# Last half tile of a streamed matrix loaded by SyncE and ScalarE, two late tiles applied on ScalarE

### What is the reference?

```python
# x: (8192, 64), adj: (8192, 8192), W: (64, 64), b: (64), all float32
h = x @ W
out = layernorm(x + adj @ h + b, axis=-1)   # eps 1e-5, no scale or offset
```

### Which lines change?

Of tile 63 GpSimd loads only the first 1024 columns of each quadrant, as one lot instead of 512, 512, 512, 256 and 256. The last 1024 columns come as two lots of 512, each by four plain transfers: quadrants 0 and 1 by SyncE, 2 and 3 by ScalarE, once the second piece of the first lot has landed. VectorE transposes them in four steps of 256 columns, and TensorE waits for each step. Tiles 60 and 61 are applied by an activation on ScalarE, with a shift from GpSimd, instead of on VectorE; tile 62's moments are taken behind the last transposition.

```diff
--- before.py
+++ after.py
@@ -39,8 +39,14 @@
     EPS = 1e-5
     LAST = BLOCKS - 1
 
-    LOTS = {TILES - 2: (1024, 1024), TILES - 1: (512, 512, 512, 256, 256)}
+
+
+    LOTS = {TILES - 2: (1024, 1024), TILES - 1: (1024,)}
+    TAIL, TAIL_LOTS = 512, 2
     END = TILES - len(LOTS)
+    TAIL_AT = QUAD - TAIL * TAIL_LOTS
+
+    TAIL_FROM = 1
     PAIRS = (TILES - 2 * TPB) // 2
     PAIRED = 2 * PAIRS
     TURN = 1024
@@ -48,7 +54,7 @@
     STEPS = 3
     MAGIC = 0x5F3759DF - (1 << 31)
     assert XP == 2 * SQ and CHUNKS == XP and SPT * QUAD >= XP * F
-    assert all(sum(widths) == QUAD for widths in LOTS.values())
+    assert sum(LOTS[TILES - 2]) == QUAD and sum(LOTS[TILES - 1]) == TAIL_AT
 
     ctx = ExitStack()
     with ctx:
@@ -90,6 +96,9 @@
         late_moments = sb("late_moments", [P, TPB, 2])
         late_var = sb("late_var", [P, TPB])
         late_rstd = sb("late_rstd", [P, TPB])
+        late_scaled = sb("late_scaled", [P, POOLED])
+        late_shift = sb("late_shift", [P, POOLED])
+        minus_one = sb("minus_one", [P, POOLED])
 
         acc = [pb(f"acc{i}", [P, ROWS]) for i in range(2)]
         rows_ps = [pb(f"rows_ps{i}", [P, TPB, F]) for i in range(2)]
@@ -106,6 +115,7 @@
         part_landed = [[sem(f"part_landed{i}_{s}") for s in range(SPT)] for i in range(RING)]
         lot_landed = {(n, k): [sem(f"lot_landed{n}_{k}_{s}") for s in range(SPT)]
                       for n, widths in LOTS.items() for k in range(len(widths))}
+        tail_landed = [sem(f"tail_landed{k}") for k in range(TAIL_LOTS)]
         part_turned = sem("part_turned")
         lot_turned = sem("lot_turned")
         tile_done = sem("tile_done")
@@ -127,6 +137,9 @@
         late_moments_ready = sem("late_moments_ready")
         late_var_ready = sem("late_var_ready")
         late_rstd_ready = sem("late_rstd_ready")
+        late_scaled_ready = sem("late_scaled_ready")
+        late_shift_ready = sem("late_shift_ready")
+        late_applied = sem("late_applied")
         root_ready = sem("root_ready")
         late_normed_ready = sem("late_normed_ready")
         last_stored = sem("last_stored")
@@ -136,20 +149,37 @@
         out_v = out.rearrange("(b p t) k -> b p t k", b=BLOCKS, t=TPB)
         out_tile = out.rearrange("(b t p) k -> b t p k", b=BLOCKS, t=TPB)[LAST]
 
+        adj_last = adj[(TILES - 1) * P:TILES * P, :].rearrange("(s q) (a w) -> a q s w", q=SQ, a=NQ)
+
+        def columns(n, at, width):
+
+            place = ring[:, n % RING, :, :].rearrange("p s w -> p (s w)")
+            return place[:, at * SPT:(at + width) * SPT].rearrange("p (s w) -> p s w", s=SPT)
+
         def lots(n):
 
-
-            place = ring[:, n % RING, :, :].rearrange("p s w -> p (s w)")
             at = 0
             for k, width in enumerate(LOTS[n]):
-                yield k, at, width, place[:, at * SPT:(at + width) * SPT].rearrange("p (s w) -> p s w", s=SPT)
+                yield k, at, width, columns(n, at, width)
                 at += width
+
+        def load_tail(eng, quadrants):
+
+            eng.wait_ge(lot_landed[TILES - 1, 0][TAIL_FROM], 16)
+            for k in range(TAIL_LOTS):
+                at = TAIL_AT + k * TAIL
+                for a in quadrants:
+                    eng.dma_start(columns(TILES - 1, at, TAIL)[a * SQ:(a + 1) * SQ, :, :],
+                                  adj_last[a, :, :, at:at + TAIL]).then_inc(tail_landed[k], 16)
+
 
 
         lot_turns = {}
         for n, widths in LOTS.items():
             for k, width in enumerate(widths):
                 lot_turns[n, k] = max(lot_turns.values(), default=0) + SPT * width // TURN
+        TURNS = max(lot_turns.values())
+        SLICE = TURN // SPT
 
         def spills(i):
 
@@ -165,10 +195,15 @@
         def _(sp):
             sp.dma_start(x_sb, x.rearrange("(p m) k -> p m k", m=XP)).then_inc(x_landed, 16)
             for b in range(LAST):
+                if b == LAST - 1:
+                    load_tail(sp, (0, 1))
                 sp.wait_ge(normed_ready, b + 1)
                 sp.dma_start(out_v[b], normed[:, b % 2, :, :]).then_inc(stored[b % 2], 16)
             for t in range(TPB):
-                sp.wait_ge(late_normed_ready, t + 1)
+                if t < POOLED:
+                    sp.wait_ge(late_applied, t + 1)
+                else:
+                    sp.wait_ge(late_normed_ready, t - POOLED + 1)
                 sp.dma_start(out_tile[t], late_normed[:, t, :]).then_inc(last_stored, 16)
             sp.wait_ge(stored[0], BLOCKS // 2 * 16)
             sp.wait_ge(stored[1], (BLOCKS // 2 - 1) * 16)
@@ -200,6 +235,12 @@
                                                 bias=shift[:, b % 2, t:t + 1], scale=rstd[:, b % 2, t:t + 1])
                 last.then_inc(normed_ready, 1)
 
+            def tile_apply(t):
+                act.wait_ge(late_shift_ready, t + 1)
+                nc.scalar.activation(late_normed[:, t, :], late_ps[t][:, 0:F], ACT.Identity,
+                                     bias=late_shift[:, t:t + 1], scale=late_rstd[:, t:t + 1]
+                                     ).then_inc(late_applied, 1)
+
             act.wait_ge(bias_landed, 16)
             for i in range(PAIRS):
                 b, t = divmod(2 * i, TPB)
@@ -225,7 +266,11 @@
                 if t == 0:
                     normalise(b - 2)
                 elif t == 1 and b == LAST:
+                    tile_apply(0)
                     normalise(LAST - 1)
+                    load_tail(act, (2, 3))
+                elif t == 2 and b == LAST:
+                    tile_apply(1)
 
         @block.tensor
         def _(pe):
@@ -336,6 +381,14 @@
                                 add_x(n, acc[n % 2])
                             elif k == 0 and c == 8:
                                 tile_to_rows(t - 1)
+                    if n == TILES - 1:
+                        for k in range(TAIL // SLICE * TAIL_LOTS):
+                            pe.wait_ge(lot_turned, TURNS + k + 1)
+                            lot = columns(n, TAIL_AT + k * SLICE // TAIL * TAIL, TAIL)
+                            at = k * SLICE % TAIL
+                            for c in range(SLICE // SQ):
+                                last = multiply(n, (TAIL_AT + k * SLICE) // SQ + c,
+                                                lot[:, :, at + c * SQ:at + (c + 1) * SQ])
                 last.then_inc(tile_done, 1)
             tile_to_rows(TPB - 1)
 
@@ -393,10 +446,7 @@
                                             ALU.subtract, ALU.mult).then_inc(root_ready, 1)
 
             def tile_apply(t):
-                if t < POOLED:
-                    dve.wait_ge(late_rstd_ready, t + 1)
-                else:
-                    dve.wait_ge(root_ready, (t - POOLED + 1) * (STEPS * 2 + 2))
+                dve.wait_ge(root_ready, (t - POOLED + 1) * (STEPS * 2 + 2))
                 nc.vector.tensor_scalar(late_normed[:, t, :], late_ps[t][:, 0:F], late_moments[:, t, 0:1],
                                         late_rstd[:, t:t + 1], ALU.subtract, ALU.mult).then_inc(late_normed_ready, 1)
 
@@ -432,13 +482,14 @@
                         tile_moments(0)
                     elif (n, k) == (END, 1):
                         row_shift(LAST - 1)
-                        tile_apply(0)
                     elif (n, k) == (END + 1, 0):
                         tile_moments(1)
-                    elif (n, k) == (END + 1, 1):
-                        tile_apply(1)
-                    elif (n, k) == (END + 1, 3):
-                        tile_moments(2)
+            for k in range(TAIL_LOTS):
+                dve.wait_ge(tail_landed[k], NQ * 16)
+                lot = columns(TILES - 1, TAIL_AT + k * TAIL, TAIL)
+                for at in range(0, TAIL, SLICE):
+                    turn(lot[:, :, at:at + SLICE].rearrange("p s (c r) -> p s c r", r=SQ)).then_inc(lot_turned, 1)
+            tile_moments(2)
             tile_rstd(2)
             tile_apply(2)
             tile_moments(3)
@@ -468,6 +519,7 @@
             pool.memset(fold[:, :], 0.0).then_inc(consts_zeroed, 1)
             pool.memset(minus_half[:, :], -0.5).then_inc(consts_zeroed, 1)
             pool.memset(eps[:, :], EPS).then_inc(consts_zeroed, 1)
+            pool.memset(minus_one[:, :], -1.0).then_inc(rest_zeroed, 1)
             pool.wait_ge(consts_zeroed, 4)
             pool.affine_select(out=ident[:, :], in_=ident[:, :], compare_op=ALU.not_equal, fill=1.0,
                                base=0, pattern=[[-1, P]], channel_multiplier=1).then_inc(consts_zeroed, 1)
@@ -496,7 +548,7 @@
                 if n == RING - 1:
 
                     pool.wait_ge(consts_ready, 1)
-                    pool.wait_ge(rest_zeroed, 2)
+                    pool.wait_ge(rest_zeroed, 3)
                     lot = 0
                     for m in LOTS:
                         for k, at, width, _ in lots(m):
@@ -530,6 +582,12 @@
                 pool.wait_ge(var_eps_ready, LAST + t + 1)
```

(6 more changed lines are left out.)

### What does the profiler show before the change?

How to read it: one execution, slowest core, us unless ns; L and a number is a source line. 1 busy time by engine, 2 the same in 40 slices (tenths; PEclk the granted TensorE clock), 3 DMA queues, 4 the chain that set the end, 5 groups by cost and what they waited for, 6 DMA issues and landing times.

```text
span 668.9 us, 13015 instructions
## 1 busy us (share of the span) xinstructions
PE 547.1 (82%) x5952; PEld 438.6 (66%) x5952; DVE 607.5 (91%) x431; ACT 47.2 (7%) x143; POOL 288.2 (43%) x355
## 2 busy tenths in 40 slices
PE   4698896978969699686987958789695996998896
PEld 4665774655856467674665746566584674798896
DVE  3899999989999999899999989999998989989997
ACT  3400000000000000010010000000010000001010
POOL 7704445153452524544154451434525145357750
PEclk9987897998979989898997979989799897999898
DMA  9999999999999999999999999999999999999992
GB/s 357 421 422 422 421 418 420 421 421 420 420 421 421 421 420 421 421 419 422 421 416 423 420 420 421 419 422 416 421 412 424 420 411 422 411 422 420 416 395 72
DMA packets 41382, 273.50 MB, mean 409 GB/s; under 512 B 5488, under 2 KB 7408, under 8 KB 9456
## 3 DMA queue, kind: packets, MB, share of 16 engines
q0 software_dynamic: 38208, 268.45, 96.7%
q1 hardware_dynamic: 2880, 4.20, 1.8%
q10 hardware_dynamic: 240, 0.03, 0.0%
HBM read 270.57 MB, written 2.10 MB: 408 GB/s over the span
## 4 chain that ended last, share of the span: by engine, by line
PE 43%; DMA 37%; POOL 9%; DVE 7%; issue 4%; ACT 0%; POOLq 0%; DVEq 0%
DMA ring<-in_adj_dram,quarter 37%; PE acc L263 25%; POOL ring L458 8%; DVE ring L404 7%; PE acc L265 5%; PE h_ps L267 5%; PE rows_ps L290 4%; PE acc L272 3%; PE acc L281 1%; POOL quarter L452 0%; POOL rstd L484 0%; DVE slope L388 0%; PE late_ps L297 0%; PE h_ps L281 0%; PE h_ps L297 0%
## 5 line engine op out<-in xcount | busy, mean ns | idle before, releaser
L404 DVE STREAM_TRANSPOSE ring<-ring 128x2048 f32<-128x2048 f32 (+1 forms) x264 | 587.1, 2238 | 55.9 <-DMA ring<-in_adj_dram,quarter 54.9
L263 PE MATMUL acc<-ring,h 128*64 128x256 f32 x2816 | 342.7, 399 | 83.0 <-DVE ring L404 82.3
L458 POOL DMA_INDIRECT ring<-in_adj_dram,quarter x248 | 235.0, 948 | 346.8 <-PE acc L263 224.2
L263 PEld LDWEIGHTS acc<-ring,h 128*64 128x64 f32 x2816 | 231.3, 145 | 176.4 <-issue 92.0
L265 PE MATMUL acc<-ring,h 128*64 128x128 f32 x768 | 87.7, 282 | 18.4 <-DVE ring L404 18.4
L267 PE MATMUL h_ps<-ring,h 128*64 128x128 f32 x768 | 86.8, 279 | 0.0
L265 PEld LDWEIGHTS acc<-ring,h 128*64 128x64 f32 x768 | 59.5, 140 | 21.2 <-issue 16.0
L272 PE MATMUL acc<-ring,h 128*64 128x128 f32 x1024 | 61.2, 278 | 4.8 <-DVE ring L404 4.8
L272 PEld LDWEIGHTS acc<-ring,h 128*64 128x64 f32 x1024 | 58.5, 140 | 6.0 <-issue 4.3
L267 PEld LDWEIGHTS h_ps<-ring,h 128*64 128x64 f32 x768 | 60.7, 142 | 0.0
L214 ACT ACTIVATE sum_t<-acc,bias_col 128x256 f32<-128x256 f32 x22 | 10.4, 474 | 426.3 <-PE acc L263 377.6
(11 more groups left out here) (45 smaller groups left out, 65.3 us busy)
## 6 DMA issues: line engine op xcount, KB each, us to landing
ring<-in_adj_dram,quarter POOLq DMA_INDIRECT x248, 18.0
ring<-in_x_dram SPq DMA_DIRECT2D x1, 2048.0 KB, 8.3
out_dram<-normed SPq DMA_DIRECT2D x15, 128.0 KB, 7.7
ring<-in_adj_dram,piece POOLq DMA_INDIRECT x28, 24.6
out_dram<-late_normed SPq DMA_DIRECT2D x4, 32.0 KB, 2.5
w<-in_L_gnn_W_dram ACTq DMA_DIRECT2D x2, 16.0 KB, 6.3
bias_col<-in_L_gnn_b_dram ACTq DMA_DIRECT2D x1, 0.2 KB
```

Of the source, the lines that this page charges most:

```text
L263: return nc.tensor.matmul(acc[i % 2][e * F:(e + 1) * F, 0:2 * P], h[:, chunk, :], rows, start=start, stop=stop)
L404: return nc.vector.transpose(at, at)
L458: pool.indirect_dma_start(ring[:, n % RING, s, :], None, adj_quarters, bass.IndirectOffsetOnAxis(ap=quarter[:, j:j + 1], axis=0),).then_in ...
```

### How fast was the old version?

| | before |
|---|---|
| time, median of 3 runs | 670.89 us (670.7 to 670.91) |
| profiled execution: time / span | 670.71 us / 668.9 us |
| PE / DVE / POOL / ACT busy | 82% / 91% / 43% / 7% |
| transposes of `ring` on DVE (L404) | 264, 587.1 us busy |
| mean DMA rate over the span | 409 GB/s |
| chain that ended last | PE 43%, DMA 37%, POOL 9%, DVE 7%, issue 4% |

### What happened to the run time?

The kernel needs nearly the same time, 0.26% more.

| | before | after |
|---|---|---|
| time, median | 670.81 us (670.58 to 670.93, 11 runs) | 672.25 us (671.95 to 674.01, 11 runs) |
| ratio to before | | 1.0026, 95% interval 1.0019 to 1.0034 |
| profiled execution: time / span | 670.71 / 668.9 us | 674.01 / 672.2 us |
| DVE / POOL / ACT busy | 91% / 43% / 7% | 90% / 40% / 7% |

The change made the kernel slower by 0.26%, 1.44 us. The new kernel varies by 2.1 us over its eleven executions, the old one by 0.35 us here and by 0.74 us over the 19 executions beside the experiments.

The account below looks back on a forecast made before the run. The prediction took TensorE to bound the kernel where the change acts. Nothing leaves the path and 0 to 1 us of waiting comes onto it, giving 671.2 us, range 670.2 to 673.0.

Parts of the forecast that it names:

- the sum: Whole kernel: nothing leaves the path and 0 to 1 us of waiting comes onto it.
- TensorE is the bound from 639.6 us on: Tiles 61 to 63, to 663.0 us: TensorE almost gapless; the 0.64 us taken from VectorE is off the path.
- Waiting for the whole 1024 wide first lot: Tile 63's first lot: transposed near 654.6 us, 0.5 us before TensorE wants it.
- The tail is issued at 651.2 us: Tile 63's last columns: ScalarE issues after block 14; 2.5 us latency plus 2.6 to 5.2 us for 1 MB.
- From a late landing: Tile 63's end: four transpositions of 1.2 us and TensorE's last eight chunks, 1 us, end near 662 to 663 us.
- The strongest rival: Tile 63's tail: ScalarE's half lands near 661 us, VectorE still owes tile 62's normalisation; 674 us, no separate chance given.

### Why the prediction came out as it did

The measured time is 672.25 us against 670.81 before, slower by 0.26%. It lies in the range that was given (670.2 to 673.0 us), but 671.2 us had been called likeliest, with a chance of 0.60 for the same and 0.29 for slower, and the sum allowed 0 to 1 us of waiting where 1.44 us were lost. The cause of the loss is the landing of the tail, the last tile's last 1024 columns of each quadrant, through the queues of SyncE and ScalarE, which hold it back until a piece of the tile's first lot has landed (the release): with those columns put back on GpSimd, and all else of the change kept, the kernel took 670.84 us (ratio 1.000, interval 0.9992 to 1.0009). That the time lies in the range is in part luck: it is wide enough for a landing later than the one that was reckoned.

- *TensorE is the bound from 639.6 us on, so nothing that the change takes from VectorE or GpSimd lies on the path.* Right. With the tail on GpSimd VectorE still idles 1.05 us before the last tile's moments, and the time is that of before.
- *Waiting for the whole 1024 wide first lot costs nothing, as it is turned 0.5 us ahead.* Right: its transpositions end at 654.55 us, and TensorE goes on to tile 63 at 655.3 with no gap.
- *The tail is issued at 651.2 us, when ScalarE has normalised block 14, and lands at 656 to 659 us.* The landing is the term that was mis-sized. In the profile the two lots were there at 657.7 and 661.8 us. The issue was nearly right (650.5), but for another reason: the landing of a piece released both queues, and ScalarE issued its first transfer while its activations still ran, to 651.35 us. The sum had only ScalarE's 1 MB in it. SyncE's half waits for the same piece and starts with it, so 2.1 MB were to come, behind what was left of the first lot. With the release put two pieces later, so that no other load ran beside them, these 2.1 MB took 10.6 us from release to use: 1.9 us in which little moved, 6.9 us at 309 GB/s and 1.8 us for the last few packets and the signal. The sum had 5 to 8 us, which is 2.5 us of latency and 1 MB at 200 to 400 GB/s. The rate was inside these bounds; the bytes were half of what came, and 2.5 us stood where 3.7 were measured.
- *From a late landing four transpositions and 1 us of TensorE lead to the end, near 662 to 663 us.* The addition is wrong: 656 to 659 us and 5.8 us make 661.8 to 664.8, so that up to 1.8 us of waiting followed from the prediction's own terms. It also left out a step. Tile 62's moments, root and applying, 2.9 us of VectorE from the end of the last transposition to tile 63's moments, had been put behind that transposition. TensorE's way to tile 63's rows takes 2.1 us, so in the profile VectorE adds 0.83 us. Whether this costs the kernel time is not shown: with tile 62 applied on ScalarE too, the profile has the 0.83 us back at that place, but the kernel took 672.40 us, no less than 672.25. In the prediction this debt stood only in the rival.
- *The strongest rival: SyncE's half shares the engines with the first lot, ScalarE's lands near 661 us, VectorE still owes tile 62's steps, the time is 674 us.* That is nearly what the profiled execution, the slowest of eleven, did (661.8 and 674.01 us); only it was a transfer of SyncE that landed last, 9.0 us from its issue, where ScalarE's took 6.8 us at most. For the median execution 1.76 us less would put the landing at about 660 us, an estimate, as no median execution was profiled.

Why did neither other moment of release help? Released 2.2 us later (652.67 us), the tail had no other load beside it and the kernel took 675.62 us. Released 2.55 us earlier, it took 673.77 us: the tail was there 1 us sooner than in the profile after, but the last piece of the first lot came late (VectorE waited 2.59 us for it) and TensorE began tile 63 2.6 us later. The Trainium skill, "DMA: Bandwidth & Descriptors", section "Queues, rings and completion order", says that each transfer engine takes turns between the queue rows that have work for it, a packet at a time; the trace agrees in so far as the piece issued long before fell behind once the tail had been queued beside it. GpSimd's own transfers slowed down, too. In the two lines below (packets, MB, share of the 16 engines) they move 0.85 MB in 4 us at a share of 51.8% with no tail beside them (kernel after, 646.5 to 650.5 us), and 0.29 MB in 6 us at 19.4% beside the tail (released earlier, 650 to 656 us). For engines that are busy all the time that makes 410 GB/s (0.85 MB over 0.518 x 4 us) and 249 GB/s (0.29 MB over 0.194 x 6 us).

```profile
q0 software_dynamic: 236, 0.85, 51.8%
```

```profile
q0 software_dynamic: 84, 0.29, 19.4%
```

The Trainium skill, "DMA: Bandwidth & Descriptors", section "Issuing engine by pattern", calls the SyncE and ScalarE path generally faster than GpSimd's; for these transfers, which differ in shape too, the measurement is the other way, 309 against 421 GB/s at full engines, and it decides for them.

The old order has neither trouble. GpSimd queues its lots 14 to 28 us before they land, behind one another on one queue: the engines never wait for a release, and in the profile before VectorE waits for none of the lots. In the profile after the rate had already fallen to 213 GB/s from 646.5 to 650.5 us, while the tail was still held back; with the tail on GpSimd it was 405 in the same stretch:

```profile
646.50:650.50 4.00, 4.00 (x72) 3.76 (x70) 4.00 (x6) 1.10 (x4) 0.33 (x2) 1.00 0.52 213
```

```profile
646.50:650.50 4.00, 4.00 (x74) 3.76 (x70) 4.00 (x5) 1.37 (x5) 0.15 (x1) 1.00 1.04 405
```

The first line is of the kernel after, the second of the one with the tail back on GpSimd; the last two numbers are the DMA share and GB/s.

Not settled: why the plain transfers move less at full engines. It is no fixed rate of their queues: with the release two pieces later they moved 385 GB/s from 655 to 656 us and 281 from 656 to 660, at a share of 1.09 and 1.06. They differ from GpSimd's in more than the queue: each fills 32 partitions with four runs of 2 KB instead of 128 partitions with one, and two queues work at once. None of these was varied alone. Nor was the tail issued through these queues as early as GpSimd issues it; only three moments between 647.9 and 652.7 us were tried.

### What carries over to other kernels?

When a load is moved from a queue that is filled far ahead to one that is released by a landing, reckon it from the release: the start, all bytes released at that moment and not one engine's half, at a rate measured with as many transfers under way, and the last packets with their signal. Look at what stands behind the last landing on the engine that takes it: steps that were free while another engine was the bound can come onto the path when the landing is late. And when a gate is moved either way and loses both ways, look for transfers that compete before looking for a better moment: here the earlier release made the load ahead of the tail late.

### What did the runs show of the hardware?

- Transfers issued by SyncE and ScalarE (32 partitions each, four runs of 2 KB) moved 309 GB/s at a DMA share of 1.05, with no other load and some 0.2 MB of stores beside them, and within that 385 and then 281 GB/s; GpSimd's indirect ones 421 GB/s at 1.02. The same busy share came with rates from 281 to 421 GB/s.
- A piece of tile 62's or 63's lots, issued by GpSimd, took 28.5 us at most from issue to landing in the kernel after; with the tail queued 2.55 us earlier one took 31.9 us, though it had been issued at 624.6 us, long before.
- Reckoned for engines that are busy all the time, GpSimd's transfers moved 410 GB/s with no tail beside them and 249 GB/s beside it.
- ScalarE issued a transfer at 650.50 us while activations that stand ahead of it in the program ran to 651.35 us.
- In the kernel with the release two pieces later, after waits of 0.70 and 2.40 us for the two lots, TensorE ran sixteen matmuls at full clock in 1.09 us and the next sixteen in 1.84 us at a granted clock of 0.55 (1.2 GHz for most of it). In the kernel after, after one wait of 1.77 us, all 32 took 2.22 us at full clock.
